# 48 instead of 20 warm-up products ahead of the turned embedding, ungated weight loads and new job orders in a language-model tower on 8 cores

**Profiler page.** One profiled execution on the slowest core, in us unless ns is written; L12 is line 12 of the kernel. 1 busy time (PEld: TensorE's weight loads), 2 busy tenths in 40 slices (PEclk: granted clock), 3 DMA queues, 4 the chain that ended last, 5 costly groups with the idle time before them and its releaser, 6 DMA issues.

```text
span 124.1 us, 2051 instructions; the slowest of 8 cores (119.1 to 124.1 us)
## 1 busy us (share of the span) xinstructions
PE 103.6 (83%) x623; PEld 65.3 (53%) x623; DVE 76.3 (61%) x198; ACT 72.3 (58%) x217; POOL 72.5 (58%) x72
## 2 busy tenths in 40 slices
PE   0009999999999975939969998799999999799990
PEld 0007756464654333423544356354789788786860
DVE  2030062889996999991897899930566458775201
ACT  0401124589969878957669986641267777755500
POOL 2240011021792930999089789999999993994000
PEclk9999999999999999995999999999999999999999
DMA  0570879999999999999999999754000920000202
GB/s 1 74 178 10 207 237 291 257 368 284 303 288 289 306 317 289 328 304 296 279 286 282 266 286 331 238 127 132 0 0 9 335 81 5 0 0 0 84 0 84
DMA packets 14486, 23.13 MB, mean 186 GB/s; under 512 B 1440, under 2 KB 6560, under 8 KB 14476
## 3 DMA queue, kind: packets, MB, share of 16 engines
q1 hardware_dynamic: 9004, 14.25, 39.7%
q0 software_dynamic: 4704, 8.73, 25.8%
q10 hardware_dynamic: 768, 0.03, 0.4%
HBM read 22.48 MB, written 0.52 MB: 185 GB/s over the span
## 4 chain that ended last, share of the span: by engine, by line
PE 48%; DMA 27%; POOL 15%; issue 5%; DVE 3%; SPq 1%; POOLq 0%
DMA w_hi<-w_t 22%; POOL w_lo L334 9%; PE bank L753 5%; DMA emb_w<-tok_b 5%; PE bank L754 5%; PE scores L769 4%; PE bank L673 4%; PE scores L770 4%; PE scores L653 3%; PE scores L753 3%; PE scores L754 3%; PE scores L697 3%; PE scores L737 2%; POOL k_split L328 2%; PE bank L762 1%
## 5 line engine op out<-in xcount | busy, mean ns | idle before, releaser
L334 POOL TENSOR_TENSOR w_lo<-w,w_hi 128x512 fp32r<-128x512 f32 (+1 forms) x24 | 27.9, 1183 | 7.3 <-DMA w_hi<-w_t 7.3
L401 ACT ACTIVATE probs<-scores,neg_max 128x256 f32<-128x256 f32 x64 | 29.6, 486 | 3.1 <-DVE neg_max L508 2.8
L508 DVE TENSOR_REDUCE neg_max<-scores 128x4 f32<-128x1024 f32 x16 | 19.5, 1221 | 6.0 <-PE scores L697 5.9
L697 PE MATMUL scores<-k_split,q_all 64*128 64x512 f32 x64 | 18.7, 667 | 1.9 <-ACT probs L401 1.9
L519 DVE SCALAR_TENSOR_TENSOR probs<-probs,ratio 128x256 f32<-128x256 f32 x32 | 14.8, 511 | 0.0
L401 ACT ACTIVATION_READ_ACCUMULATOR probs<-scores,neg_max 128x1 f32 x64 | 14.0, 219 | 0.0
L705 PE MATMUL bank<-ident,probs 128*128 128x128 f32 x64 | 10.5, 283 | 2.5 <-DVE probs L519 1.8
L406 ACT ACTIVATE d_t<-bank 128x512 f32<-128x512 f32 x16 | 9.7, 606 | 4.8 <-PE bank L705 4.6
L705 PEld LDWEIGHTS bank<-ident,probs 128*128 128x128 f32 x64 | 7.1, 142 | 8.2 <-issue 5.6
L753 PE MATMUL bank<-w_lo,q_t 128*128 128x512 f32 (+1 forms) x28 | 11.2, 402 | 0.0
L339 POOL TENSOR_TENSOR w_lo<-weights,w_hi_a 128x512 fp32r<-128x512 f32 x8 | 10.9, 1366 | 0.0
(11 more groups left out here) (141 smaller groups left out, 197.5 us busy)
## 6 DMA issues: line engine op xcount, KB each, us to landing
w<-w_t SPq DMA_DIRECT2D x4, 1024.0 KB, 20.2
w_hi<-w_t POOLq DMA_DIRECT2D x4, 1024.0 KB, 16.8
weights<-w_t SPq DMA_DIRECT2D x3, 768.0 KB, 25.1
w<-w_t SPq DMA_DIRECT2D x2, 768.0 KB, 29.0
w_hi<-w_t POOLq DMA_DIRECT2D x2, 768.0 KB, 20.5
w_hi_a<-w_t POOLq DMA_DIRECT2D x2, 768.0 KB, 7.2
weights<-wq_t SPq DMA_DIRECT2D x2, 512.0 KB, 7.5
weights<-wk_t SPq DMA_DIRECT2D x2, 512.0 KB, 7.6
```

What stands on the lines that cost most here:

```text
L334: pool.tensor_tensor(low, raw, high.bitcast(F32), ALU.subtract).then_inc(lo_ok, 1)
L401: activation(probs[:, n % SLOTS, a, :], b[0][:, a * T:(a + 1) * T], ACT.Exp, bias=neg_max[:, n, a:a + 1], accum_out=sums[:, n, a:a + 1]).t ...
L508: vec.tensor_reduce(neg_max[:, 2 * n:2 * n + 2, :].rearrange("p u a -> p (u a)"), scores[n % 2][:, :].rearrange("p (a t) -> p a t", a=4), ...
L697: last = matmul(b[s][:, :], q_all[rows, c, y, i * P:(i + 1) * P], k_split[rows, c, :, :].rearrange("p a t -> p (a t)"), start=True, stop=True)
```

**Old kernel.**

| | before |
|---|---|
| median of 3 runs | 124.73 us (124.13 to 125.21) |
| the profiled execution's own time | 125.94 us |
| span of its slowest core (core 5); of all cores | 124.1 us; 119.1 to 124.1 us |
| mean granted TensorE clock by core | 0.967 to 1.0 |
| busy: TensorE / VectorE / ScalarE / GpSimd | 103.6 / 76.3 / 72.3 / 72.5 us |
| DMA read and written over the span | 22.48 and 0.52 MB |
| chain that ended last: TensorE / DMA / GpSimd / issue | 48% / 27% / 15% / 5% |

**Reference program.**

```python
h = (emb[x] @ W + b) * sqrt(512)                        # x: 8 x 256 ids; emb: 12500 x 75; D = 512
z = layernorm(h)                                        # differential attention, 16 heads of 2 x 16
q, k, v = z @ Wq.T, z @ Wk.T, z @ Wv.T
p1, p2 = softmax(q1 @ k1.T / 4), softmax(q2 @ k2.T / 4)
attn = p1 @ v - lambda_full * (p2 @ v)                  # lambda_full from four vectors of 16
attn = attn * rsqrt(mean(attn**2) + eps) * subln * (1 - LAMBDA_INIT)
h = h + attn @ Wo.T
xq = quant(layernorm(h))                                # 127 / max|x| of a row, rounded, clipped
x1, x3 = split(xq @ w13.T)                              # 512 -> 2 x 1408
inner = rmsnorm(relu(x1)**2 * x3) * norm_w
h = h + quant(inner) @ w2.T                             # 1408 -> 512
```

**Modification.** The 20 warm-up products (128x256, bf16, on the identity alone) become 48, and they stand before ET in TensorE's list instead of behind it; they wait only for the identity. SyncE no longer waits for the gathered rows before it issues the weight loads. The four lists are new: among others, TensorE has a part of GW before VT and six parts instead of five before the first QK, GpSimd issues all six loads of rounded w13 (HI) before it makes the last two `k_split`, and ScalarE and VectorE take the lambda jobs (LM) earlier. One filling product moves from DT 3 to IT (0, 0), and most PSUM banks are given out anew. The products, copies and bytes of the computation stay the same. The lists are cut here to their first jobs.

```diff
-WARM_UPS = 20
+WARM_UPS = 48
...
-PE_ORDER = [('ET', 0), ('WU', 0), ('VT', 0), ('GW', (0, 0, 0)), ('EM', 0), ('EM', 1), ('GW', (0, 0, 1)), ('GW', (1, 0, 0)), ('GW', (1, 0, 1)), ('VS', 0), ('GW', (0, 1, 0)), ('QK', 0), ('QK', 1), ('S', 0), ('S', 1), ('GW', (0, 1, 1)), ('GW', (1, 1, 0)), ('GW', (1, 1, 1)), ('S', 2), ('DT', 0), ('QK', 2), ('S', 3), ('QK', 3), ('GW', (2, 0, 0)), ('GW', (2, 0, 1)), ('S', 4), ('DT', 1), ('GW', (2, 1, 0)), ('GW', (2, 1, 1)), ('DT', 2), ('S', 5), ('V', 0), ('V', 1), ('S', 6), ('DT', 3), ('S', 7), ('AV', 0), ('DT', 4), ('S', 8), ('AV', 1),
...
+PE_ORDER = [('WU', 0), ('ET', 0), ('GW', (0, 0, 0)), ('VT', 0), ('GW', (0, 0, 1)), ('EM', 0), ('EM', 1), ('GW', (1, 0, 0)), ('GW', (1, 0, 1)), ('GW', (0, 1, 0)), ('VS', 0), ('GW', (0, 1, 1)), ('QK', 0), ('QK', 1), ('S', 0), ('S', 1), ('GW', (1, 1, 0)), ('GW', (1, 1, 1)), ('GW', (2, 0, 0)), ('S', 2), ('QK', 2), ('S', 3), ('GW', (2, 0, 1)), ('DT', 0), ('QK', 3), ('S', 4), ('GW', (2, 1, 0)), ('GW', (2, 1, 1)), ('DT', 1), ('S', 5), ('DT', 2), ('V', 0), ('V', 1), ('S', 6), ('DT', 3), ('S', 7), ('AV', 0), ('DT', 4), ('S', 8), ('DT', 5),
...
-ACT_ORDER = [('ET', 0), ('VT', 0), ('HE', 0), ('GE', (0, 0)), ('HE', 1), ('LM', 1), ('GE', (1, 0)), ('VS', 0), ('QE', 0), ('QE', 1), ('EXP', 0), ('EXP', 1), ('EXP', 2), ('GE', (0, 1)), ('GE', (1, 1)), ('EXP', 3), ('DT', 0), ('QE', 2), ('EXP', 4), ('EXP', 5), ('EXP', 6), ('EXP', 7), ('GE', (2, 0)), ('DT', 1),
...
+ACT_ORDER = [('LM', 1), ('ET', 0), ('VT', 0), ('GE', (0, 0)), ('HE', 0), ('HE', 1), ('GE', (1, 0)), ('VS', 0), ('GE', (0, 1)), ('QE', 0), ('QE', 1), ('EXP', 0), ('EXP', 1), ('GE', (1, 1)), ('EXP', 2), ('EXP', 3), ('EXP', 4), ('QE', 2), ('EXP', 5), ('GE', (2, 0)), ('EXP', 6), ('EXP', 7), ('DT', 0), ('QE', 3),
...
-DVE_ORDER = [('EC', 0), ('LN', 0), ('LN', 1), ('VS', 0), ('LM', 0), ('QE', 0), ('QE', 1), ('MAX', 0), ('LM', 1), ('MAX', 1), ('RT', 0), ('MIX', 0), ('MAX', 2), ('QE', 2), ('RT', 1), ('MAX', 3), ('QE', 3), ('MIX', 1), ('RT', 2), ('MIX', 2), ('RT', 3), ('MIX', 3), ('MAX', 4), ('MAX', 5),
...
+DVE_ORDER = [('EC', 0), ('LM', 0), ('LN', 0), ('LN', 1), ('VS', 0), ('LM', 1), ('QE', 0), ('QE', 1), ('MAX', 0), ('MAX', 1), ('RT', 0), ('MIX', 0), ('MAX', 2), ('QE', 2), ('RT', 1), ('MAX', 3), ('QE', 3), ('RT', 2), ('MIX', 1), ('MIX', 2), ('RT', 3), ('MAX', 4), ('MAX', 5), ('VE', 0),
...
-POOL_ORDER = [('LN', 0), ('LN', 1), ('HI', 0), ('QE', 2), ('QE', 3), ('HI', 1), ('HI', 2), ('HI', 3), ('LO', (0, 0)), ('LO', (0, 1)), ('LO', (0, 2)), ('LO', (0, 3)), ('LO', (1, 0)), ('LO', (1, 1)), ('HI', 4), ('HI', 5), ('MS', 0), ('LO', (1, 2)), ('LO', (1, 3)), ('LO', (2, 0)), ('MS', 1), ('LO', (2, 1)), ('LO', (2, 2)), ('LO', (2, 3)), ('LO', (3, 0)), ('LO', (3, 1)),
...
+POOL_ORDER = [('LN', 0), ('LN', 1), ('HI', 0), ('HI', 1), ('HI', 2), ('HI', 3), ('HI', 4), ('HI', 5), ('QE', 2), ('QE', 3), ('LO', (0, 0)), ('LO', (0, 1)), ('LO', (0, 2)), ('LO', (0, 3)), ('LO', (1, 0)), ('MS', 0), ('LO', (1, 1)), ('LO', (1, 2)), ('LO', (1, 3)), ('LO', (2, 0)), ('LO', (2, 1)), ('MS', 1), ('LO', (2, 2)), ('LO', (2, 3)), ('LO', (3, 0)), ('LO', (3, 1)),
...
-FILL = {('DT', 3): 1}
+FILL = {('IT', (0, 0)): 1}
...
-    ('WU', 0): 0, ('ET', 0): 4, ('VT', 0): 6, ('EM', 0): 3, ('EM', 1): 1, ('VS', 0): 1,
-    ('V', 0): 6, ('V', 1): 5, ('GW', (0, 0)): 2, ('GW', (1, 0)): 6, ('GW', (0, 1)): 5, ('GW', (1, 1)): 6,
-    ('GW', (2, 0)): 5, ('GW', (2, 1)): 7, ('NORM', 0): 6, ('NORM', 1): 5, ('NORM', 2): 1, ('NORM', 3): 2,
-    ('NORM', 4): 3, ('WO', 0): 7, ('WO', 1): 1, ('QT', 0): 0, ('QT', 1): 3, ('U1', (0, 0)): 7,
-    ('U3', (0, 0)): 4, ('U1', (0, 1)): 3, ('U3', (0, 1)): 1, ('U1', (0, 2)): 6, ('U3', (0, 2)): 4, ('U1', (1, 0)): 7,
-    ('U3', (1, 0)): 5, ('U1', (1, 1)): 6, ('U3', (1, 1)): 3, ('U1', (1, 2)): 2, ('U3', (1, 2)): 0, ('IT', (0, 0)): 4,
-    ('IT', (0, 1)): 7, ('IT', (0, 2)): 2, ('DN', 0): 1, ('IT', (1, 0)): 7, ('IT', (1, 1)): 3, ('IT', (1, 2)): 4,
+    ('WU', 0): 0, ('ET', 0): 4, ('VT', 0): 6, ('EM', 0): 0, ('EM', 1): 3, ('VS', 0): 6,
+    ('V', 0): 6, ('V', 1): 7, ('GW', (0, 0)): 3, ('GW', (1, 0)): 5, ('GW', (0, 1)): 4, ('GW', (1, 1)): 4,
+    ('GW', (2, 0)): 5, ('GW', (2, 1)): 7, ('NORM', 0): 7, ('NORM', 1): 7, ('NORM', 2): 0, ('NORM', 3): 2,
+    ('NORM', 4): 7, ('WO', 0): 7, ('WO', 1): 3, ('QT', 0): 4, ('QT', 1): 4, ('U1', (0, 0)): 5,
+    ('U3', (0, 0)): 1, ('U1', (0, 1)): 4, ('U3', (0, 1)): 7, ('U1', (0, 2)): 5, ('U3', (0, 2)): 7, ('U1', (1, 0)): 4,
+    ('U3', (1, 0)): 1, ('U1', (1, 1)): 7, ('U3', (1, 1)): 0, ('U1', (1, 2)): 4, ('U3', (1, 2)): 7, ('IT', (0, 0)): 3,
+    ('IT', (0, 1)): 7, ('IT', (0, 2)): 6, ('DN', 0): 1, ('IT', (1, 0)): 7, ('IT', (1, 1)): 2, ('IT', (1, 2)): 4,
...
             load_half(0, wq_t, 0)
-            for i in range(TT):
-                sp.wait_ge(gathered[i], 16)
             load_half(1, wk_t, 0)
             load_half(0, wq_t, 1)
             load_half(1, wk_t, 1)
```

More of the change, by code:

```diff
@@ L107, in on_dve @@
     return (kind, n) in DVE_RESTS if kind in ("LO", "LO2") else n in DVE_NORM_W
-PE_ORDER = [('ET', 0), ('WU', 0), ('VT', 0), ('GW', (0, 0, 0)), ('EM', 0), ('EM', 1), ('GW', (0, 0, 1)), ('GW', (1, 0, 0)), ('GW', (1, 0, 1)), ('VS', 0), ('GW', (0, 1, 0)), ('QK', 0), ('QK', 1), ('S', 0), ('S', 1), ('GW', (0, 1, 1)), ('GW', (1, 1, 0)), ('GW', (1, 1, 1)), ('S', 2), ('DT', 0), ('QK', 2), ('S', 3), ('QK', 3), ('GW', (2, 0, 0)), ('GW', (2, 0, 1)), ('S', 4), ('DT', 1), ('GW', (2, 1, 0)), ('GW', (2, 1, 1)), ('DT', 2), ('S', 5), ('V', 0), ('V', 1), ('S', 6), ('DT', 3), ('S', 7), ('AV', 0), ('DT', 4), ('S', 8), ('AV', 1), ('DT', 5), ('S', 9), ('SQ', 0), ('DT', 6), ('S', 10), ('DT', 7), ('RB', 0), ('S', 11), ('AV', 2), ('DT', 8), ('AV', 3), ('S', 12), ('SQ', 1), ('DT', 9), ('DT', 10), ('RB', 1), ('S', 13), ('WO', (0, 0)), ('DT', 11), ('AV', 4), ('S', 14), ('AV', 5), ('S', 15), ('WO', (0, 1)), ('DT', 12), ('SQ', 2), ('WO', (0, 2)), ('WO', (0, 3)), ('DT', 13), ('RB', 2), ('AV', 6), ('DT', 14), ('SQ', 3), ('DT', 15), ('WO', (1, 0)), ('AV', 7), ('WO', (1, 1)), ('QT', 0), ('RB', 3), ('SQ', 4), ('U1', (0, 0, 0)), ('U1', (0, 0, 1)), ('RB', 4), ('WO', (1, 2)), ('WO', (1, 3)), ('U3', (0, 0, 0)), ('U3', (0, 0, 1)), ('U1', (0, 1, 0)), ('U1', (0, 1, 1)), ('U3', (0, 1, 0)), ('U3', (0, 1, 1)), ('U1', (0, 2, 0)), ('U3', (0, 2, 0)), ('U3', (0, 2, 1)), ('QT', 1), ('U1', (0, 2, 1)), ('U1', (1, 0, 0)), ('U1', (1, 0, 1)), ('U1', (1, 1, 0)), ('U1', (1, 1, 1)), ('U3', (1, 0, 0)), ('U3', (1, 0, 1)), ('U3', (1, 1, 0)), ('U3', (1, 1, 1)), ('U1', (1, 2, 0)), ('U1', (1, 2, 1)), ('IT', (0, 0)), ('U3', (1, 2, 0)), ('U3', (1, 2, 1)), ('IT', (0, 1)), ('DN', (0, 0)), ('IT', (0, 2)), ('DN', (0, 1)), ('DN', (0, 2)), ('DN', (0, 3)), ('DN', (0, 4)), ('IT', (1, 0)), ('IT', (1, 1)), ('IT', (1, 2)), ('DN', (1, 0)), ('DN', (1, 1)), ('DN', (1, 2)), ('DN', (1, 3)), ('DN', (1, 4))]
@@ L111 @@
-ACT_ORDER = [('ET', 0), ('VT', 0), ('HE', 0), ('GE', (0, 0)), ('HE', 1), ('LM', 1), ('GE', (1, 0)), ('VS', 0), ('QE', 0), ('QE', 1), ('EXP', 0), ('EXP', 1), ('EXP', 2), ('GE', (0, 1)), ('GE', (1, 1)), ('EXP', 3), ('DT', 0), ('QE', 2), ('EXP', 4), ('EXP', 5), ('EXP', 6), ('EXP', 7), ('GE', (2, 0)), ('DT', 1), ('QE', 3), ('GE', (2, 1)), ('DT', 2), ('EXP', 8), ('EXP', 9), ('EXP', 10), ('EXP', 11), ('DT', 3), ('EXP', 12), ('EXP', 13), ('DT', 4), ('EXP', 14), ('EXP', 15), ('US', 0), ('EXP', 16), ('DT', 5), ('EXP', 17), ('DT', 6), ('EXP', 18), ('EXP', 19), ('DT', 7), ('RB', 0), ('EXP', 20), ('EXP', 21), ('DT', 8), ('US', 1), ('EXP', 22), ('EXP', 23), ('DT', 9), ('DT', 10), ('RB', 1), ('EXP', 24), ('EXP', 25), ('EXP', 26), ('DT', 11), ('EXP', 27), ('US', 2), ('EXP', 28), ('EXP', 29), ('EXP', 30), ('DT', 12), ('EXP', 31), ('DT', 13), ('RB', 2), ('US', 3), ('DT', 14), ('L1', 0), ('DT', 15), ('L3', 0), ('US', 4), ('QT', 0), ('RB', 3), ('RB', 4), ('L1', 1), ('G1', (0, 0)), ('L3', 1), ('G1', (0, 1)), ('G3', (0, 0)), ('QT', 1), ('G1', (0, 2)), ('G3', (0, 1)), ('G3', (0, 2)), ('G1', (1, 0)), ('G1', (1, 1)), ('IM', (0, 0)), ('IM', (0, 1)), ('IM', (0, 2)), ('G3', (1, 0)), ('G3', (1, 1)), ('G1', (1, 2)), ('IT', (0, 0)), ('G3', (1, 2)), ('IT', (0, 1)), ('IT', (0, 2)), ('IM', (1, 0)), ('IM', (1, 1)), ('IM', (1, 2)), ('IT', (1, 0)), ('IT', (1, 1)), ('IT', (1, 2))]
@@ L112 @@
```

(6 more changed lines are left out.)

**After the run.** The kernel now needs 4.4% more time.

The kernel became slower: 130.25 us median of 4 runs against 124.97 us before, ratio 1.0441 with a 95% interval of 1.0366 to 1.0517. The profiled execution took 130.38 us; the spans of its cores are 123.3 to 128.6 us (before 119.1 to 124.1), and core 6 is the slowest. The medians count every run, among them one of the kernel before at 136.18 us, while ratios and intervals leave out the runs in which one die took over 1% longer than the other at a lower granted clock, or which took over 1.5% longer than the fastest run of their kernel.

What follows compares the result with a forecast made beforehand. TensorE was taken to bound the start and, with GpSimd close behind, the end, with mixed work between. A start about 2.8 us earlier was to leave 2.4 us at the end: 122.3 us, range 120.2 to 125.0.

Steps and rivals of the forecast that it cites:

- The warm-up products in the idle time before the projection is there: Kernel start: all 48 warm-up products run in TensorE's idle time up to 9.55 us and likelier end near 9.2 us.
- Turning the rows 2.8 us earlier, and the whole start with them: Kernel start: TensorE turns the gathered rows near 11.6 us instead of 14.37, shifting the whole start by about 2.8 us.
- The weights no longer stop for the gather, which brings 3 us of loading forward: DMA in 9.5 to 14.2 us: ungated weight loads come 3 us earlier, so GpSimd, which waited 7.3 us, moves too.
- strongest way to slower: Start and attention: loads delay the gather 3 us or more, warm-ups stay slow, orders cost 2 us; 126.7 us, slower 0.12.
- Both later limits move with the start: From 82 to 108 us: TensorE and GpSimd, both nearly always busy, move earlier; 2.4 us comes off the end.
- The new orders win or lose some tenths: Engine job lists, whole kernel: the new orders may gain or lose some tenths of a us.

**Why the prediction was wrong.**

The main cause of the slower kernel is that SyncE no longer waits for the gathered rows before it issues the weight loads. With that wait alone put back into the changed kernel it took 126.77 us instead of 130.25 us, and the first scores (the first product of queries with keys, median of the 8 cores; "the middle core" below) came at 21.07 us instead of 25.21 us. With the wait alone taken out of the kernel before, it took 130.89 us instead of 125.1 us, a size that rests on one run. Five more weight loads of 512 KB beside the gather made the rows land 7.95 us after their issue instead of 4.5 us (9.1 to 10.0 instead of 3.8 to 5.0 us on the slowest cores), and on the slowest core the small vectors of lambda and of the norm weight were there at 15.7 us instead of about 10 us.

The new orders are a second cause, about as large. With the wait back the kernel was still 2.0% slower than before, and at 126.77 us it would have missed the predicted range (120.2 to 125.0 us) as well. As an estimate from the ratios, the missing wait has 2.3% of the loss (1.0441 against 1.0203), the orders and banks 2.6% (1.0203 against 0.994), each give or take about 1.4%, and the 48 warm-up products give 0.6% back. The two losses need not add up in every mix: taking the wait out of the kernel before cost it as much as the whole change did.

**The warm-up products in the idle time before the projection is there: right.** The forecast was an end near 9.2 us, 20 products at 1.2 GHz and the rest at 2.4 GHz. All 48 took 7.13 us and ended at 8.66 us on the slowest core (8.3 to 9.9 us on all). The two paces are read from the products alone, on the slowest core 6 of them between 3 and 4 us and 12 between 6 and 7 us; the granted clock reads 1.00 all the while, as it did under the 20 products before, which took 0.22 us each.

**Turning the rows 2.8 us earlier, and the whole start with them: wrong in size even without the crowding.** The prediction read its start from the slowest core, where the old warm-up products held the rows back from about 10.8 to 14.37 us. That core was the latest of the eight; the others turned their rows at 10.86 to 13.04 us, 0.8 to 2.2 us after they were there. With the 48 products alone, the wait kept, the first scores of the middle core came 1.7 us earlier (19.32 against 21.04 us) and the kernel took 0.6% less (ratio 0.994, 0.9894 to 0.9987). Five cores then waited 1.4 to 2.6 us for the first half of Wk, which is issued behind the rows, and the slowest core sets the time.

**The weights no longer stop for the gather, which brings 3 us of loading forward: this is the step that failed first.** The loading came forward, from 92 to 285 GB/s in 9.5 to 14.2 us, and GpSimd no longer waited for rounded w13 at all (7.3 us before). But the gap in the DMA rate was what let the rows through. The prediction named the crowding only as its strongest way to slower and priced it at 3 us on the rows and 126.7 us in all, with a chance of 0.12 for a kernel slower by over 1%. The rows alone lost 4.5 us on the slowest cores (from 10.8 to about 15.3 us; the median of the 8 cores lost about 3.5 us from issue to landing), and two things it had not counted came on top.

The first is the order of ScalarE's list. The changed list begins with the lambda exponential, which needs the small vectors, so the copy of the turned embedding, which needs none of them, ran at 16.25 us although its input was ready near 9.3 us and ScalarE's table load ended at 9.70 us, and TensorE waited 7.44 us. The prediction spoke of the lists only as winning or losing some tenths and never asked what each list's first job waits for. By itself this place costs little: with the lambda jobs back and the loads still ungated the kernel took 129.43 us and the first scores came at 24.48 us instead of 25.21 us, since the rows were late as well. With the wait in place it costs nothing that can be measured (126.77 us with the lambda jobs in front, 127.94 us with them back, overlapping intervals).

The second is TensorE's clock. It was granted at 1.00 up to the end of the warm-up products, but TensorE was then idle from 9.3 to 16.7 us on the slowest core, and the clock granted in 12 to 16 us was 0.50, that is 1.2 GHz. The answer by stretch of that core, two stretches of it:

```profile
9.50:16.70 7.20, 0.00 (x0) 0.00 (x0) 0.44 (x3) 0.72 (x3) 0.00 (x0) 0.67 1.00 307
16.70:22.90 6.20, 6.19 (x14) 3.52 (x15) 0.45 (x1) 0.76 (x2) 0.00 (x0) 0.56 1.00 327
```

Its first products (L671, four of them) took 1.99 us there; the same products of the kernel before took 1.03 us at full clock, shown here with its first scores:

```profile
14.67 1.03 PE L673 MATMUL scores<-weights,emb_ct 128*76 128x256 f32 x4
22.88 1.99 PE L697 MATMUL scores<-k_split,q_all 64*128 64x512 f32 x8
```

From the start of these products to the first scores it took 11.9 us (16.71 to 28.61 us), and from the turned rows to the first scores before 8.5 us (14.37 to 22.88 us); of the 3.4 us between them 0.9 us is the sixth part of the weight products that now stands ahead of the scores, and the rest, about 2.5 us (an estimate), fits the lower clock. What the Trainium skill says in "TensorE: Matmul & The Clock Gate", under "What's actually happening", is that the throttled clock is the default and activity releases it; the trace agrees, at 0.50 after the idle time and 1.00 from 23 us on.

**Both later limits move with the start: right, but it carried the loss through instead of a gain.** From the first scores to the end the middle core took 100.8 us, before 100.3 us. Nothing of the late start was made up, though DMA and GpSimd were ahead.

**The new orders win or lose some tenths: the second step that failed.** With the wait put back but all else of the change kept the ratio is 1.0203 (1.0084 to 1.0323), and with the warm-up products alone 0.994 (0.9894 to 0.9987). The orders, banks and the moved filling product between them cost about 2.6%, or 3 us. With the lambda jobs back in their old places as well it took 127.94 us, so it is not their place. On the middle cores 1.75 us of it lie ahead of the first scores (21.07 against 19.32 us) and 0.8 us behind (101.4 against 100.6 us). Ahead of them, the products of Wk start 0.9 us later (15.46 against 14.56 us), and from there to the scores it takes 5.67 instead of 4.78 us, because the new list has one part of the weight products more there (0.86 us at full clock). Which of the other moves costs the rest was not run and stays open.

**What to carry to other kernels.**

A wait that holds back large loads may be what lets small, urgent transfers land: before removing it, list the small transfers that are under way beside those loads, and what waits for each. After a reordering, ask of each engine's first jobs which transfer they wait for, since an in-order list makes everything behind them wait as well. Read a saving at the start on all cores, not on the slowest one, and look at the transfer that becomes the next limit.

**What the runs showed of the hardware that was not expected.**

- A queue of its own did not shield small transfers. The rows went over q0 and the vectors over q10, the weights over q1. On the slowest core the last of the vectors' transfers of 0.1 KB was issued at 7.1 us and what waits for it went on at 15.70 us, 8.6 us later; before, these transfers landed in 5.5 to 6.1 us. In the Trainium skill, "DMA: Bandwidth & Descriptors", section "Queues, rings and completion order", each DMA engine takes turns between the queues at packet granularity. The trace agrees in so far as rows and vectors were slowed but not shut out: they landed in 8.6 to 10 us while DMA ran at 172 to 351 GB/s in 6 to 16 us, and Wv, issued from 7.13 us on, landed behind them, 11.1 us after its issue.
- Issuing itself slowed down. ScalarE's four transfers of 0.1 KB took 5.76 us to issue instead of 2.00 us, and SyncE's two loads of Wv, 512 KB each, took 5.01 us instead of 1.88 us (3.2 to 5.4 instead of 1.1 to 2.3 us over the 8 cores).
